# A pre-norm transformer layer on eight cores: first norm, keys, values and first queries computed by blocks of 512 tokens

### What is the reference?

```python
def layer(x):                     # x: 8 x 2048 tokens x 2048 channels, float32
    x = x + attention(layernorm(x))
    return x + ffn(layernorm(x))

def attention(x):                 # 16 query heads, 4 key/value heads, width 128
    q, k, v = x @ wq.T + bq, x @ wk.T + bk, x @ wv.T + bv
    q = q * cos + rotate_half(q) * sin    # cos and sin depend on the HEAD, not the token
    k = k * cos + rotate_half(k) * sin
    scores = q @ k.T / sqrt(128) + tril(ones)   # 1 is added on and below the diagonal
    return softmax(scores) @ v @ wo.T + bo

def ffn(x):                       # hidden width 8192
    return gelu(x @ proj1.T + b1) @ proj2.T + b2
```

### What does the change do?

x comes in a second layout, four blocks of 512 tokens in four tiles of 1 MB each, through three staging buffers on the gpsimd queue; the constants move to ScalarE's queue. Each block has its own sums, scale and normalising, and its keys, first queries and values are projected while the tiles of the next block are cast, squared and summed, in a fixed order on each engine. Weights of keys and first queries come ahead of those of values. The casts of x go into the tile of the normalised x, which is normalised in place. A rotation is two ScalarE instructions and one on VectorE that scales from PSUM and adds. V's bias is no longer added by a matmul of one row; it is added to the turned attention output. The ten norms move into the blocks. In the attention loop FILL changes, the third step's projection goes behind the values, and the norms of later keys move to earlier steps. The diff, cut to its core:

```diff
+    xst = [at(f"xst{i}", 128, 2048, F32, QB + 4 * KB + 8 * KB * i)
+           for i in range(3)]
...
+        K0, Q0, Q1 = 0, KVH, KVH + 1
+        pre = [(kv, 0) for kv in range(KVH)]
+        pre += [(Q0, 0), (Q1, 0)]
+        pre += [(kv, 1) for kv in range(KVH)]
+        pre += [(Q0, 1), (Q1, 1)]
+        pre += [(kv, 2) for kv in range(KVH)]
+        pre += [(Q0, 2), (Q0, 3)]
+        pre += [(kv, 3) for kv in range(KVH)]
...
+            @block.gpsimd
+            def _(g):
+                def load(k):
+                    g.dma_start(out=xst[k % 3][:],
+                                in_=xt_h[k * 128:(k + 1) * 128, :]
+                                ).then_inc(x_in[k % 3], 16)
+                for k in range(3):
+                    load(k)
+                g.memset(ones128[:], 1.0).then_inc(consts_pool)
+                g.memset(v1r[:, :, :, 128:129], 1.0).then_inc(v_ones)
+                for k in range(3, 16):
+                    g.wait_ge(xb_cast, k - 2)
+                    g.wait_ge(x_sq, k - 2)
+                    load(k)
+                g.wait_ge(consts_in, 16 * 11)
+                g.tensor_copy(ident[:], identf[:]).then_inc(consts_pool)
...
             @block.tensor
...
+                def statistics(k):
+                    b, q = divmod(k, 4)
+                    if q == 0 and b >= 1:
+                        t.wait_ge(ln1_dve, 2 * b)
+                    t.wait_ge(xb_cast, k + 1)
+                    t.wait_ge(x_sq, k + 1)
+                    for cc in range(4):
+                        c = 4 * q + cc
+                        x0 = c * T + b * 512
+                        t.matmul(psS[:], ones128[:], xn1[:, x0:x0 + 512],
+                                 start=(c == 0), stop=(c == NC_ - 1))
+                        last = t.matmul(psSS[:], ones128[:],
+                                        sq[k % 2][:, cc * 512:(cc + 1) * 512],
+                                        start=(c == 0), stop=(c == NC_ - 1))
+                    last.then_inc(x_sums)
+                def project(o, b):
+                    n = n_pre[o, b]
+                    t.wait_ge(w_cast, 2 * o + 2)
+                    if n >= 2:
+                        t.wait_ge(pre_out, n - 1)
+                    for c in range(NC_):
+                        if c % 4 == 0:
+                            t.wait_ge(xn_done, 4 * b + c // 4 + 1)
+                        x0 = c * T + b * 512
+                        last = t.matmul(psk[n % 2][:],
+                                        tile(o)[:, c * 128:(c + 1) * 128],
+                                        xn1[:, x0:x0 + 512],
+                                        start=(c == 0), stop=(c == NC_ - 1))
+                    last.then_inc(pre_mm)
+                def values(j):
+                    t.wait_ge(w_cast, 2 * (W_V + 4))
+                    t.wait_ge(xn_done, 4 * (j // 4) + 4)
                     if j >= 2:
                         t.wait_ge(v_out, j - 1)
...
-                    t.matmul(psvt[j % 2][:], ones1[:], bvr_bf[:],
-                             start=False, stop=True).then_inc(v_mm)
+                        x0 = c * T + j * 128
+                        last = t.matmul(psvt[j % 2][:], xn1[:, x0:x0 + 128],
+                                        tile(W_V + c // 4)[:, c % 4 * KVD:
+                                                           (c % 4 + 1) * KVD],
+                                        start=(c == 0), stop=(c == NC_ - 1))
+                    last.then_inc(v_mm)
...
+                t.wait_ge(consts_pool, 1)
+                for k in range(4):
+                    statistics(k)
+                project(0, 0)
+                project(1, 0)
+                statistics(4)
+                project(2, 0)
+                statistics(5)
+                project(3, 0)
+                statistics(6)
+                statistics(7)
+                norm(t, 0)
+                project(Q0, 0)
+                project(Q1, 0)
+                statistics(8)
+                project(0, 1)
+                project(1, 1)
+                statistics(9)
+                norm(t, 1)
+                project(2, 1)
+                norm(t, 2)
+                statistics(10)
+                project(3, 1)
+                project(Q0, 1)
+                statistics(11)
+                norm(t, 3)
+                project(Q1, 1)
+                values(0)
+                norm(t, 4)
+                values(1)
+                norm(t, 5)
+                for j in range(2, 8):
+                    values(j)
+                project(0, 2)
+                project(1, 2)
+                statistics(12)
+                project(2, 2)
+                statistics(13)
+                project(3, 2)
+                statistics(14)
+                project(Q0, 2)
+                statistics(15)
+                norm(t, 6)
+                values(8)
+                norm(t, 7)
+                for j in range(9, 12):
+                    values(j)
+                project(Q0, 3)
+                project(0, 3)
+                project(1, 3)
+                norm(t, 8)
+                project(2, 3)
+                norm(t, 9)
+                project(3, 3)
+                for j in range(12, 16):
+                    values(j)
...
+                def scale(b):
+                    a.wait_ge(x_sums, 4 * b + 4)
+                    a.activation(t2_b[:], psS[:], AF.Square,
+                                 scale=f32(1.0 / C)).then_inc(ln1_act)
+                    a.wait_ge(ln1_dve, 2 * b + 1)
+                    if b >= 1:
+                        a.wait_ge(xn_done, 4 * b)
+                    a.activation(t2_b[:], t2_b[:], AF.Ln,
+                                 bias=f32(EPS)).then_inc(ln1_act)
+                    a.wait_ge(ln1_act, 3 * b + 2)
+                    a.activation(ab_b[:], t2_b[:], AF.Exp,
+                                 scale=f32(-0.5)).then_inc(ln1_act)
...
+                def rotate(o, b):
+                    n = n_pre[o, b]
+                    ssin, bias, i = ((ssin_s, bkrot, o) if o < KVH else
+                                     (ssin_s, bqrot, o - KVH))
+                    a.wait_ge(pre_mm, n + 1)
+                    if n >= 2:
+                        a.wait_ge(pre_out, n - 1)
+                    a.activation(tmpk[n % 2][0:64, :], psk[n % 2][64:128, :],
+                                 AF.Identity, bias=bias[0:64, i:i + 1],
+                                 scale=ssin[0:64, i:i + 1])
+                    a.activation(tmpk[n % 2][64:128, :], psk[n % 2][0:64, :],
+                                 AF.Identity, bias=bias[64:128, i:i + 1],
+                                 scale=ssin[64:128, i:i + 1]).then_inc(pre_rot)
...
+                def cast_x(k):
+                    b, q = divmod(k, 4)
+                    v.wait_ge(x_in[k % 3], 16 * (k // 3 + 1))
+                    v.tensor_copy(
+                        xn1r[:, 4 * q:4 * q + 4, b * 512:(b + 1) * 512],
+                        xst[k % 3][:].rearrange("p (c t) -> p c t", t=512)
+                    ).then_inc(xb_cast)
+                def variance(b):
+                    v.wait_ge(ln1_act, 3 * b + 1)
+                    v.wait_ge(x_sums, 4 * b + 4)
+                    v.scalar_tensor_tensor(
+                        out=t2_b[:], in0=psSS[:], scalar=1.0 / C, in1=t2_b[:],
+                        op0=ALU.mult, op1=ALU.subtract).then_inc(ln1_dve)
+                    v.wait_ge(ln1_act, 3 * b + 3)
+                    v.scalar_tensor_tensor(
+                        out=bma_b[:], in0=psS[:], scalar=-1.0 / C, in1=ab_b[:],
+                        op0=ALU.mult, op1=ALU.mult).then_inc(ln1_dve)
+                    v.wait_ge(ln1_dve, 2 * b + 2)
+                def normalise(k):
+                    b, q = divmod(k, 4)
+                    rows = xn1r[:, 4 * q:4 * q + 4, b * 512:(b + 1) * 512]
+                    v.tensor_mul(rows, rows, ab_b[:].unsqueeze(1).to_broadcast(
+                        [128, 4, 512])).then_inc(xn_half)
+                    v.wait_ge(xn_half, k + 1)
+                    v.tensor_add(rows, rows, bma_b[:].unsqueeze(1).to_broadcast(
+                        [128, 4, 512])).then_inc(xn_done)
+                def rotated(o, b):
+                    n = n_pre[o, b]
+                    i = o if o < KVH else o - KVH
+                    v.wait_ge(pre_rot, n + 1)
+                    v.scalar_tensor_tensor(
+                        out=pre_block(o, b), in0=psk[n % 2][:],
+                        scalar=cos_s[:, i:i + 1], in1=tmpk[n % 2][:],
+                        op0=ALU.mult, op1=ALU.add).then_inc(pre_out)
...
+                for k in range(4):
+                    cast_x(k)
+                variance(0)
+                normalise(0)
+                normalise(1)
+                cast(v, 0)
+                normalise(2)
+                normalise(3)
+                cast(v, 1)
+                cast_x(4)
+                rotated(0, 0)
+                cast(v, 2)
+                cast_x(5)
```

(306 more changed lines are left out.)

304 lines of the change are left out of this document (80 added, 224 removed).

### Where does the old version spend its time?

One profiled execution on the slowest core, in us unless ns is written; L12 is line 12 of the kernel. 1 busy time (PEld: TensorE's weight loads), 2 busy tenths in 40 slices (PEclk: granted clock), 3 DMA queues, 4 the chain that ended last, 5 costly groups with the idle time before them and its releaser, 6 DMA issues.

```text
span 3112.8 us, 43173 instructions; the slowest of 8 cores (3105.1 to 3112.8 us)
## 1 busy us (share of the span) xinstructions
PE 2914.3 (94%) x16480; PEld 1429.1 (46%) x16480; DVE 1152.0 (37%) x1900; ACT 835.1 (27%) x740; POOL 53.8 (2%) x97
## 2 busy tenths in 40 slices
PE   4098899999999999999999999999999999999998
PEld 1033455565566544444444444444444444444443
DVE  2602555555655445542312313213213223223222
ACT  3114677777777611120010010010010110110100
POOL 0000000000000100000000000001000000000000
PEclk9599899999999999999999999999999999999999
DMA  7111000000000545855555555559855555555565
GB/s 228 54 42 54 15 28 29 15 28 27 17 29 29 170 137 185 277 155 149 154 154 147 151 156 144 160 149 276 243 144 158 154 149 149 152 147 153 157 173 172
DMA packets 107625, 397.54 MB, mean 128 GB/s; under 512 B 12833, under 2 KB 13089, under 8 KB 105378
## 3 DMA queue, kind: packets, MB, share of 16 engines
q1 hardware_dynamic: 92450, 336.06, 38.4%
q0 software_dynamic: 12672, 50.34, 4.9%
q10 hardware_dynamic: 2304, 8.39, 0.7%
HBM read 369.57 MB, written 25.17 MB: 127 GB/s over the span
## 4 chain that ended last, share of the span: by engine, by line
PE 89%; DVE 4%; issue 2%; DMA 2%; ACT 2%; SPq 0%; DVEq 0%; ACTq 0%; POOLq 0%
PE psD L1057 28%; PE psS L1077 14%; PE psSS L1077 14%; PE psD L951 7%; PE pv L617 7%; PE sc L578 6%; PE psQ L596 6%; PE psqk L448 2%; PE psvt L404 2%; DMA xstg<-xT 2%; ACT pr L693 1%; PE psN L565 1%; DVE xn L295 1%; DVE xn L292 1%; ACT sq L257 1%
## 5 line engine op out<-in xcount | busy, mean ns | idle before, releaser
L1057 PE MATMUL psD<-xb,w_bf 128*128 128x512 bf16 x4096 | 885.8, 379 | 0.0
L366 DVE CAST w_bf<-w_st 128x1024 bf16<-128x1024 f32 x616 | 399.4, 687 | 755.3 <-PE psD L1057 666.7
L1057 PEld LDWEIGHTS psD<-xb,w_bf 128*128 128x128 bf16 x4096 | 400.8, 98 | 483.3
L1095 ACT ACTIVATE hblk<-psD,b1f 128x1024 bf16<-128x1024 f32 x128 | 142.8, 1115 | 1512.7 <-PE psD L1057 1512.7
L1077 PE MATMUL psS<-hblk,w_bf 128*128 128x512 bf16 x2048 | 452.5, 379 | 12.7 <-DVE w_bf L366 12.7
L1077 PE MATMUL psSS<-hblk,w_bf 128*128 128x512 bf16 x2048 | 452.5, 379 | 0.0
L617 PE MATMUL pv<-v,pr 128*128 128x129 bf16 x4096 | 321.7, 220 | 6.6 <-DVE on L801 6.2
L617 PEld LDWEIGHTS pv<-v,pr 128*128 128x128 bf16 x4096 | 271.6, 97 | 119.2 <-issue 17.3
L1077 PEld LDWEIGHTS psS<-hblk,w_bf 128*128 128x128 bf16 x2048 | 199.9, 98 | 256.2 <-issue 16.5
L693 ACT ACTIVATE pr<-sc,up_b 128x1024 bf16<-128x1024 f32 x256 | 282.6, 1115 | 111.1 <-PE sc L578 109.7
L1077 PEld LDWEIGHTS psSS<-hblk,w_bf 128*128 128x128 bf16 x2048 | 200.3, 98 | 241.7
(11 more groups left out here) (102 smaller groups left out, 1145.7 us busy)
## 6 DMA issues: line engine op xcount, KB each, us to landing
w_st<-p_t SPq DMA_DIRECT2D x512, 512.0 KB, 5.7
w_st<-wo_t SPq DMA_DIRECT2D x64, 512.0 KB, 5.0
w_st<-wq_t SPq DMA_DIRECT2D x32, 512.0 KB, 4.7
outT<-r1b POOLq DMA_DIRECT2D x32, 512.0 KB, 8.3
xstg<-xT SPq DMA_DIRECT2D x8, 1024.0 KB, 6.3
xstg<-xT POOLq DMA_DIRECT2D x8, 1024.0 KB, 6.2
r1acc<-xT POOLq DMA_DIRECT2D x16, 512.0 KB, 14.8
r1b<-xT POOLq DMA_DIRECT2D x16, 512.0 KB, 7.9
```

Source lines behind the costliest of these rows:

```text
L366: v.tensor_copy(dst, w_st[k % 3][:]).then_inc(w_cast)
L1057: last = t.matmul(psh[n % 2][:, ns * 512:(ns + 1) * 512], w_bf[w % 3][:, c * 128:(c + 1) * 128], xn2_cols(hf, c, ns), start=(c == 0), stop ...
L1095: a.activation(hblk[:, hc * TH:(hc + 1) * TH], psh[n % 2][:], AF.Gelu, bias=b1f[:, k:k + 1]).then_inc(h_gelu)
```

### How fast was the old version?

| what | value |
|---|---|
| median of 3 runs | 3,119.18 us (3,113.97 to 3,213.18) |
| profiled execution, own time | 3,114.41 us |
| its span on the slowest core | 3,112.8 us (all cores 3,105.1 to 3,112.8) |
| TensorE busy | 2,914.3 us, 94% of the span |
| VectorE, ScalarE busy | 1,152.0 us and 835.1 us |
| mean DMA rate over the span | 128 GB/s |
| load of a 1 MB tile of x, issue to landing | 6.3 us on the sync queue, 6.2 us on the gpsimd queue (medians) |

### What was expected?

TensorE was taken to bound the kernel (94% of the span), except before the first exponential. Gains of 99 us at the start and 8 us in the attention loop made 3,117 less 107, 3,010 us, range 2,985 to 3,042.

### Faster or slower?

The kernel now needs 3.1% less time.

| | kernel before | changed kernel |
|---|---|---|
| undisturbed executions | 3,114.0 to 3,119.2 us | 3,020.1 to 3,021.7 us |
| profiled execution, own time (span) | 3,114.4 us (3,112.8) | 3,020.4 us (3,018.9) |
| first projecting matmul | 156.2 us | 48.4 us |
| first exponential | 328.5 us | 247.9 us |
| first matmul of the output projection | 1,070.4 us | 975.2 us |

The ratio is 0.9692, with a 95% interval of 0.9664 to 0.9721.

What follows compares the result with a forecast made beforehand.

Steps and rivals of the forecast that it cites:

- It overlaps the parts: Before the first exponential: loading x, the norm and the projections, formerly one after another, overlap; the change removes little work.
- The first exponential near 228 us, a gain of 99: Start of the kernel: the exponentials begin near 228 us instead of 327, a gain of 99 us.
- Projections were to begin near 40 us: Kernel start: first block's loads in by about 31 us, scale chain and first quarter of normalising add some 9 us.
- put at about 31 us: Kernel start: the first block's 4.2 MB of x and 1.6 MB of weights arrive by then at 234 GB/s.
- 30 us for gaps and the lower clock together: Before the first exponential: 30 us added for little ready TensorE work in the first two blocks and the clock falling in gaps.
- the forecast's matmuls at 0.222 us: From projections to first exponential: 352 projection, 256 value, 96 statistics and 10 norm matmuls at 0.222 us, 158 us.
- 8 us from the attention loop: Attention loop: later third-step projection and earlier key norms hide 8 us of TensorE's 16.5 us wait for rotated queries.
- The bias add replaces a copy of the same size: V's bias: its add takes the place of a copy of the same size.
- What follows attention is the same work: Behind attention: the work is unchanged, so the gain should last to the end.

### Why was the prediction right, and where its terms were off?

The kernel was forecast at 3,010 us (2,985 to 3,042) and takes 3,020.4, 3.1% less than before. The main cause is the one forecast: stretches before the attention loop in which TensorE stood still are gone, so the first exponential comes 80.6 us earlier (247.9 us instead of 328.5); 14.6 us more come from the attention loop. From 80 to 150 us TensorE works 52.7 us where it worked 3.57. The start gained 18 us less than the forecast's 99 and the loop 7 us more than its 8; that these errors partly cancel, so that the kernel came within 10.4 us of the forecast, is luck.

Those 80.6 us (to the first exponential) fall into steps, measured by undoing them one upon the other; a step's size is that of the first exponential and holds in this order. The ten norm matmuls, answered by maxima on VectorE, give the bounds of the exponentials:

| undone, each on top of the last | kernel us | first projection us | first exponential us | step us |
|---|---|---|---|---|
| nothing (the changed kernel) | 3,020.4 | 48.4 | 247.9 | |
| projecting while x loads | 3,028.7 | 116.0 | 256.0 | 8.1 |
| normalising while x loads | 3,044.3 | 134.1 | 274.1 | 18.1 |
| keys first, values last, norms dealt in | 3,075.8 | 147.9 | 303.5 | 29.4 |
| all the rest: the kernel before | 3,117 | 156.2 | 328.5 | 25.0 |

- *It overlaps the parts*: right, but what the change is named for, projecting one block while the next comes in, is the smallest step, 8.1 us. With all projecting held back until 116.0 us TensorE then runs with hardly a gap; in the changed kernel it starts at 48.4 us and stops for casts, scales and weights. Of this head start of 68 us, an estimate from the two traces, 21 us go to the 96 statistics matmuls of the later blocks (0.216 us each), which the other kernel does before 116.0 us while it waits for x, 28 us are stops, and about 11 us the lower clock behind them; 8 are left. The largest step, 29.4 us, is the order. Keys need one weight tile to start, the values' matmuls need all four; and when the values come last, rotations, norms and bounds go on under their matmuls. By the two traces 13.9 us of the step lie ahead of the first projecting matmul and 19.2 behind the last, less 3.7 between. Putting the ten norms alone behind the last matmul of the changed kernel moved the first exponential by 11.2 us. The forecast left no time behind the last matmul and did not say why.
- *The rest*, 25.0 us, was not taken apart by runs. The traces put 12 us of it behind the last projecting matmul (34.2 us before the change, 22.2 with the old order and the new blocks), where a rotation is of 512 columns instead of 2,048 or 1,024; 8.3 us ahead of the first projection, mostly since with the blocks the last scale is formed from 512 columns instead of 2,048 and normalising starts at 94.7 us instead of 102.6; and 4.7 us in the projections themselves, which lose the 16 bias matmuls. The new layout of x does not land it sooner: the last tile came in at 82.2 us before the change and at 84.0 us in the kernel of blocks with normalising held back behind the load.
- *The first exponential near 228 us, a gain of 99*: this term was mis-sized: the exponentials begin 20 us later than that, and the gain is 80.6 us. Projections were to begin near 40 us and began at 48.4, since the first weight tile's casts stand behind the second quarter of normalising in VectorE's order, and since the block's last tile of x, put at about 31 us, was cast only at 34.0 us: its staging buffer came free late, VectorE having waited for the constants until 23.1 us. Removing that one wait brought the first cast forward by 8.3 us but the first exponential by only 1.5, so it isn't what made the estimate fail. The rest of the miss is the next term.
- *30 us for gaps and the lower clock together*: the gaps alone are 28 us. Of the 199.5 us from the first projection to the first exponential, 158.5 are the forecast's matmuls at 0.222 us and 3.0 come after the last; about 10 us are left. About as much, some 12 us by an estimate from TensorE's rows, is the time that the matmuls behind six stops of 3.6 to 10.4 us took beyond what the same matmuls take elsewhere; the forecast had one sum of 30 us for both. After a stop of 3.6 us the statistics matmuls are recorded at 0.59 to 0.64 us that take 0.38 elsewhere:

```profile
80.50 9.75 PE L479 MATMUL psk<-xn,w_bf 128*128 128x512 bf16 x31 [5.48 <-DVE w_bf L274]
93.85 0.59 PE L463 MATMUL psS<-xn,ones 128*128 128x512 bf16 x1 [3.60 <-DVE xn L640]
94.23 0.64 PE L465 MATMUL psSS<-sq,ones 128*128 128x512 bf16 x1
...
172.16 7.07 PE L479 MATMUL psk<-xn,wkbf 128*128 128x512 bf16 x31
```

  These are TensorE's timeline rows of the changed kernel: 31 recorded projecting matmuls take 9.75 us after a stop of 5.48, and 7.07 us where TensorE had not stopped. The granted clock of 80 to 150 us, 0.81, says the same: part of the stretch ran at 1.2 GHz. The Trainium skill, "TensorE: Matmul & The Clock Gate", Part 1, says that the throttled state is the default and that activity releases it; the traces agree: the granted clock was 0.50 from 80 to 150 us before the change, with 3.57 us of matmuls, and 0.81 in the same stretch after it, with 52.7.
- *8 us from the attention loop*: the mechanism was right, the size too small. The loop is 14.6 us shorter, and putting its old order back alone cost 18 us: the wait for rotated queries went from 9.0 to 16.8 us, and one of 6.1 us for the norms' maxima came back, which the forecast had not counted. These two make 14 of the 18 us.
- *The bias add replaces a copy of the same size*: not quite. The same tile takes 474 ns to add to and 414 ns to copy (medians of the kernel with the loop's old order and of the one before), 3.8 us over 64 units; with the old order the loop is 3.9 us longer than before the change. That the one makes the other was not tested by itself.
- *What follows attention is the same work*: right; the two traces differ there by 1.3 us.

### What carries over to other kernels?

When a serial start is cut into blocks, look first at what stands ahead of and behind the long row of matmuls: begin with the product that needs the fewest weights, and end with one that nothing waits for, so that the small work of the others goes on under it. That was worth 29 us here, against 8 for starting to multiply while the input was still loading: most of an early start of 68 us went into stops, into matmuls at the lower clock behind them, and into sums that would have filled the waiting anyway. And an estimate of an overlap should price the matmuls behind each stop at that clock, not the stops alone.

### What did the hardware show that was not expected?

A constant of 8 KB took 14.7 us from issue to landing. It was the last of eleven on ScalarE's queue, 0.47 MB in 1,584 packets, and three tiles of x and three half tiles of weights, 4.7 MB in all, were loaded beside it on two other queues; from its issue at 8.3 us to 23.0 us the 16 DMA engines were busy for 88% of the time, at 289 GB/s. The Trainium skill, "DMA: Bandwidth & Descriptors", section "Issuing engines are not separate DMA queues", says that transfers from different engines run on the same 16 DMA engines and interleave; the trace agrees, in that all three queues landed their data in this stretch. Whether the large loads or the ten constants ahead of it held it up was not tested. VectorE, whose first instruction needed it, stood still until 23.1 us with a tile of x already there at about 15.

Normalising with one scale row repeated over four row blocks cost what it did with a full-size operand: 1.22 us for 128x2048 in both kernels.
